# Layer normalisations moved between engines in a two-layer attention kernel, with the steps spread anew

**Profile.** How to read it: one execution, slowest core, us unless ns; L and a number is a source line. 1 busy time by engine, 2 the same in 40 slices (tenths; PEclk the granted TensorE clock), 3 DMA queues, 4 the chain that set the end, 5 groups by cost and what they waited for, 6 DMA issues and landing times.

```text
span 1029.0 us, 22505 instructions
## 1 busy us (share of the span) xinstructions
PE 813.6 (79%) x8548; PEld 382.5 (37%) x8548; DVE 711.1 (69%) x1762; ACT 563.3 (55%) x1197; POOL 377.9 (37%) x347
## 2 busy tenths in 40 slices
PE   6412777875798688889998788899887888999993
PEld 4201233332333234334443343444443434444442
DVE  7997666555435467767788677667767577888771
ACT  3400344433543354667666556776766686776782
POOL 4704477776767651443644312223001030000000
PEclk9755799987766888989999899999999999999996
DMA  7520112131122321121412321213232105121110
GB/s 254 209 102 2 39 40 58 40 81 39 21 60 82 105 63 41 41 62 42 152 54 57 88 82 41 73 32 133 75 98 70 43 22 186 43 92 35 52 35 22
DMA packets 63020, 73.68 MB, mean 72 GB/s; under 512 B 14513, under 2 KB 37568, under 8 KB 62912
## 3 DMA queue, kind: packets, MB, share of 16 engines
q1 hardware_dynamic: 54720, 71.20, 21.2%
q0 software_dynamic: 8192, 1.03, 2.1%
HBM read 29.81 MB, written 29.25 MB: 57 GB/s over the span
## 4 chain that ended last, share of the span: by engine, by line
PE 50%; DVE 19%; DMA 8%; ACT 7%; issue 6%; POOL 6%; SPq 4%; ACTq 0%; POOLq 0%; DVEq 0%
PE vbank L1215 14%; PE sbank L1204 13%; PE mbank L1188 12%; DVE mx_halves L1008 7%; DMA queries<-g_row 3%; POOL attention L653 3%; PE ybank L1149 3%; PE xbank L1228 2%; DMA att_in<-attention 2%; SPq L498 2%; DVE best_at L959 2%; ACT probs L728 2%; DVE best L958 2%; DVE stats L1040 2%; DVE left L961 2%
## 5 line engine op out<-in xcount | busy, mean ns | idle before, releaser
L1008 DVE TENSOR_REDUCE mx_halves<-mbank 128x1 f32<-128x512 f32 (+1 forms) x768 | 491.4, 684 | 175.7 <-PE mbank L1188 171.8
L728 ACT ACTIVATE probs<-sbank 128x512 f32<-128x512 f32 (+1 forms) x768 | 406.4, 565 | 208.4 <-PE sbank L1204 201.4
L1204 PE MATMUL sbank<-queries,keys 128*128 128x512 bf16 (+1 forms) x768 | 260.3, 390 | 37.5 <-ACT probs L728 19.3
L1215 PE MATMUL vbank<-probs,values 128*32 128x128 f32 (+1 forms) x6144 | 276.6, 285 | 5.5 <-ACT pv_sb L744 5.3
L1188 PE MATMUL mbank<-keys,queries 128*128 128x512 bf16 (+1 forms) x768 | 256.6, 414 | 22.7 <-DVE mx_halves L1008 15.1
L653 POOL DMA_INDIRECT attention<-o_sel,indices x128 | 139.4, 1089 | 241.1 <-DVE o_sel L1036 208.8
L1215 PEld LDWEIGHTS vbank<-probs,values 128*32 128x32 f32 x6144 | 141.1, 112 | 192.7 <-issue 140.8
L643 POOL DMA_INDIRECT q_sel<-q_tokens,indices x128 | 142.9, 1116 | 71.4 <-issue 37.7
L1188 PEld LDWEIGHTS mbank<-keys,queries 128*128 128x128 bf16 (+1 forms) x768 | 78.8, 114 | 110.7 <-DVE mx_halves L1008 33.4
L1204 PEld LDWEIGHTS sbank<-queries,keys 128*128 128x128 bf16 x768 | 68.4, 104 | 126.8 <-issue 43.9
L696 POOL TENSOR_TENSOR var<-mv,eps_t 128x8 f32<-128x8 f32 x12 | 2.5, 206 | 283.2 <-DVE mv L1043 283.1
(11 more groups left out here) (148 smaller groups left out, 632.6 us busy)
## 6 DMA issues: line engine op xcount, KB each, us to landing
keys<-k_parts SPq DMA_DIRECT2D x64, 192.0 KB, 2.7
k_parts<-k_part SPq DMA_DIRECT2D x36, 256.0 KB, 2.8
q_parts<-q_part SPq DMA_DIRECT2D x24, 256.0 KB, 2.8
queries<-q_parts SPq DMA_DIRECT2D x32, 192.0 KB, 3.3
values<-v_all SPq DMA_DIRECT2D x16, 256.0 KB, 3.0
values<-q_tokens_all SPq DMA_DIRECT2D x16, 256.0 KB, 3.2
k_parts<-q_part SPq DMA_DIRECT2D x12, 256.0 KB, 3.2
xT<-in_xT SPq DMA_DIRECT2D x4, 512.0 KB, 4.9
```

Of the source, the lines that this page charges most:

```text
L728: act.activation(probs[:, kt % RING, 0:L.nq], sbank[kt % 2][:, 0:L.nq], ACT.Exp, scale=L.scale).then_inc(exp_done, 1)
L1008: dve.tensor_reduce(mx2[0:w, u % 2, q, c:c + 1], mbank[h % M_BANKS][0:w, :], AX_X, ALU.max).then_inc(max_red, 1)
L1204: pe.matmul(sbank[kt % 2][:, 0:L.nq], keys[:, s, kt * P:kt * P + P], queries[:, s, q0:q0 + L.nq], start=True, stop=True).then_inc(score_mm, 1)
L1215: ins = pe.matmul(vbank[VW * g:VW * g + VW, 0:w], values[:, s, c:c + VW], probs[:, kt % RING, g * w:g * w + w], start=(kt == 0), stop=(kt ...
```

**Timings so far.**

| | before |
|---|---|
| time, median of 3 | 1028.24 us |
| the profiled execution's own time | 1030.79 us |
| its span in the profile | 1029.0 us |
| PE busy | 813.6 us (79%) |
| DVE busy | 711.1 us (69%) |
| ACT busy | 563.3 us (55%) |
| POOL busy | 377.9 us (37%) |
| mean granted TensorE clock | 0.884 |
| chain that ended last | PE 50%, DVE 19%, DMA 8%, ACT 7%, issue 6%, POOL 6%, SPq 4% |

**Reference program.**

```python
# x: (4, 1024, 128) f32
def _layernorm(x, axis=-1, eps=1e-05):
    m = jnp.mean(x, axis=axis, keepdims=True)
    v = jnp.var(x, axis=axis, keepdims=True)
    return (x - m) / jnp.sqrt(v + eps)

# layer 1: 16 heads of 8. The 204 queries with the largest norm attend; the other rows are zero.
Q, K, V = proj(Wq, bq), proj(Wk, bk), proj(Wv, bv)
_, top_idx = jax.lax.top_k(jnp.linalg.norm(Q, axis=2), 1024 // 5)
out_sel = softmax(Q_sel @ K.T * 8 ** -0.5) @ V
out_full = zeros.at[rows, top_idx].set(out_sel)
x = _layernorm(x + out_full @ Wo.T + bo)                  # the "first" norm
# layer 2: four segments e of 256 tokens; segment e uses the first m = 128 / 2**e columns
xn = _layernorm(x) * norm_w + norm_b                      # the "second" norm
q, k, v = per segment xn[..., :m] @ {q,k,v}_w[:, :m].T + {q,k,v}_b        # 8 heads of 16
attn_out = softmax(q @ k.T * 128 ** -0.5) @ v             # all 1024 queries
ffn = per segment attn_out[:, :, :m] @ o_w[:m, :m] + o_b[:m], zero above m, + x
x = _layernorm(x + ffn)                                   # the "third" norm
```

**Modification.** The norms of batches 1 to 3 (but for the second half of the last one) run whole on GpSimd with sums by halving. Those of batch 0 run on VectorE, as does the second half of the last norm, with GpSimd's power operation between; VectorE also takes batch 0's four subtractions that split queries and keys. ScalarE has no part in norms any more. The transposes `at` come one unit later in the mixed stretches, and the rest of the steps is spread anew. `att`, which holds layer 2's result of a batch, has two buffers. The last batch's units go through all heads for the first 512 tokens, then for the others, each with its own load; the first half's `ft`, `fo` and norm stand inside those units. In units of layer 1 inside the mixed stretches the orders of gather, turn and guard differ from before.

```diff
-             ("last", attention(L2, 3))]
+             ("last", attention(L2, 3)[0::2] + attention(L2, 3)[1::2])]
...
-def mixed_steps(b):
-    return [(1, 0, "at", 0, b), (1, 1, "at", 1, b), (2, 0, "y", 0, b), (2, 1, "y", 1, b), (3, 0, "norm1", 0, b),
-            (5, 0, "norm2", 0, b), (6, 0, "stats2", 0, b), (8, 0, "norm3", 0, b), (9, 0, "xt", 0, b), (9, 1, "xt", 1, b),
...
+    "second": [(3, 0, "at", 0, 0), (3, 1, "at", 1, 0), (3, 2, "y", 0, 0), (3, 3, "y", 1, 0), (3, 3, "stats1", 0, 0),
+               (4, 0, "stats1", 1, 0), (5, 0, "norm1", 0, 0), (5, 1, "stats2", 0, 0), (5, 2, "stats2", 1, 0), (6, 0, "norm2", 0, 0),
+               (6, 1, "xt", 0, 0), (6, 2, "xt", 1, 0), (6, 3, "q2", 0, 0), (7, 0, "q2", 1, 0), (7, 1, "k2", 0, 0),
...
+    "mix0": [(2, 0, "at", 0, 1), (2, 2, "at", 1, 1), (3, 0, "y", 0, 1), (3, 1, "y", 1, 1), (9, 0, "xt", 0, 1), (9, 1, "xt", 1, 1),
...
+    "mix1": [(2, 0, "at", 0, 2), (2, 2, "at", 1, 2), (3, 0, "y", 0, 2), (3, 1, "y", 1, 2), (5, 1, "ft", 0, 0), (6, 0, "ft", 1, 0),
+             (6, 1, "fo", 0, 0), (7, 0, "fo", 1, 0), (9, 0, "xt", 0, 2), (9, 1, "xt", 1, 2),
...
+             (13, 1, "k_second", 0, 2), (18, 0, "at", 0, 3), (18, 1, "at", 1, 3), (19, 0, "y", 0, 3), (19, 1, "y", 1, 3)],
+    "third": [(5, 0, "xt", 0, 3), (5, 1, "xt", 1, 3), (6, 0, "q2", 0, 3), (6, 1, "q2", 1, 3), (7, 0, "k2", 0, 3),
...
+    "last": [(4, 0, "ft", 0, 2), (4, 1, "ft", 1, 2), (5, 0, "fo", 0, 2), (6, 0, "fo", 1, 2), (11, 0, "ft", 0, 3), (13, 0, "fo", 0, 3)]}
-END_STEPS = [("ft", 0, B - 1), ("ft", 1, B - 1), ("fo", 0, B - 1), ("fo", 1, B - 1), ("norm4", 0, B - 1), ("norm5", 0, B - 1)]
+END_STEPS = [("ft", 1, B - 1), ("fo", 1, B - 1), ("stats3", 1, B - 1), ("norm3", 1, B - 1)]
...
+POOL_AT = {"second": [(5, "deviation", 0), (6, "deviation", 1)],
+           "mix0": [(1, "second_values", 0), (4, "norm1", 1), (5, "norm2", 1), (11, "q_rest", 1), (12, "k_rest", 1),
+                    (13, "q_last", 1), (14, "k_last", 1)],
+           "mix1": [(4, "norm1", 2), (5, "norm2", 2), (8, "norm3", 0), (11, "q_rest", 2), (12, "k_rest", 2),
...
+           "third": [(0, "norm1", 3), (1, "norm2", 3), (7, "q_rest", 3), (8, "q_last", 3), (8, "k_rest", 3), (9, "k_last", 3),
+                     (11, "norm3", 1)],
+           "last": [(6, "norm3", 2), (13, "norm3", 3)]}
...
-    if unit.layer.one or unit.v % 2 == 0:
+    if unit.layer.one or unit.v % 2 == 0 or unit.b == B - 1:
         LOADS.append([place])
...
-        att = sb("att", [P, TT, D])
+        att = [sb(f"att{i}", [P, TT, D]) for i in range(2)]
...
+            def row_sums(frm, to, n):          # GpSimd
+
+                w = D // 2
+                next_to(pool.tensor_tensor(sums_p[:, 0:n, 0:w], frm[:, :, 0:w], frm[:, :, w:2 * w], ALU.add))
+                while w > 2:
+                    w //= 2
+                    next_to(pool.tensor_tensor(sums_p[:, 0:n, 0:w], sums_p[:, 0:n, 0:w], sums_p[:, 0:n, w:2 * w], ALU.add))
+                next_to(pool.tensor_tensor(to, sums_p[:, 0:n, 0], sums_p[:, 0:n, 1], ALU.add))
+                next_to(pool.tensor_tensor(to, to, share_t[:, 0:n], ALU.mult))
+
+            def normalise(frm, to, n, rdy):    # GpSimd
+
+                mean, var, sq = mean_p[:, 0:n], var_p[:, 0:n], squares_p[:, 0:n, :]
+                row_sums(frm, mean, n)
+                next_to(pool.tensor_tensor(to, frm, mean.rearrange("p (t o) -> p t o", o=1).broadcast_to([P, n, D]), ALU.subtract))
+                next_to(pool.tensor_tensor(sq, to, to, ALU.mult))
+                row_sums(sq, var, n)
+                next_to(pool.tensor_tensor(var, var, eps_t[:, 0:n], ALU.add))
+                next_to(pool.tensor_tensor(var, var, power[:, 0:n], ALU.pow))
+                pool.tensor_tensor(to, to, var.rearrange("p (t o) -> p t o", o=1).broadcast_to([P, n, D]), ALU.mult).then_inc(rdy, 1)
...
-            def normalise(no, src, dst, rdy):  # ScalarE
-
-                act.wait_ge(rt_rdy, no + 1)
-                for t in range(TT):
-                    ins = act.activation(dst[:, t, :], src[:, t, :], ACT.Identity, bias=shift[:, t:t + 1],
-                                         scale=rstd[:, t:t + 1])
-                ins.then_inc(rdy, 1)
...
+            def normalise(t0, t1, src, dst, rdy):    # VectorE
+
+                frm, to, n = src[:, t0:t1, :], dst[:, t0:t1, :], t1 - t0
+                own(dve.tensor_tensor(to, frm, mv[:, t0:t1, 0:1].broadcast_to([P, n, D]), ALU.subtract))
+                each = rstd[:, t0:t1].rearrange("p (t o) -> p t o", o=1).broadcast_to([P, n, D])
+                dve.tensor_tensor(to, to, each, ALU.mult).then_inc(rdy, 1)
...
-                    if kt == 2:
+                    if kt == (6 if is_mixed(u) else 2):
                         for w in GATHERS.get(u, ()):
                             gather(w)
-                    if kt == 3 and u:
+                    if kt == (4 if is_mixed(u) else 3) and u:
                         turn_outputs(u - 1)
...
-                    if kt == 4:
+                    if kt == (2 if is_mixed(u) else 4):
                         turn_guard(u + 1)
```

More of the change, by code:

```diff
@@ L120 @@
 STEPS_AT = {
[4 rows of a table removed]
-               (6, 2, "k_first", 0, 0), (7, 0, "q_second", 0, 0), (7, 1, "v2", 0, 0), (7, 2, "k_second", 0, 0),
[5 rows of a table removed]
[L131 to L134, removed]
-def mixed_steps(b):
-    return [(1, 0, "at", 0, b), (1, 1, "at", 1, b), (2, 0, "y", 0, b), (2, 1, "y", 1, b), (3, 0, "norm1", 0, b),
-            (5, 0, "norm2", 0, b), (6, 0, "stats2", 0, b), (8, 0, "norm3", 0, b), (9, 0, "xt", 0, b), (9, 1, "xt", 1, b),
[L141 to L148, removed]
[4 rows of a table added]
+               (7, 1, "q_first", 0, 0), (7, 2, "q_rest", 0, 0), (7, 2, "k2", 1, 0), (7, 3, "q_second", 0, 0), (7, 3, "k_first", 0, 0),
+               (8, 0, "v2", 0, 0), (8, 0, "q_last", 0, 0), (8, 0, "k_rest", 0, 0), (8, 1, "k_second", 0, 0), (8, 1, "v2", 1, 0),
[4 rows of a table added]
+             (13, 1, "k_second", 0, 1)],
[6 rows of a table added]
+              (7, 0, "q_first", 0, 3), (7, 1, "k2", 1, 3), (8, 0, "v2", 0, 3), (8, 0, "q_second", 0, 3), (8, 1, "k_first", 0, 3),
+              (8, 1, "v2", 1, 3), (9, 0, "ft", 0, 1), (9, 1, "k_second", 0, 3), (10, 0, "ft", 1, 1), (10, 1, "fo", 0, 1),
+              (11, 0, "fo", 1, 1)],
+    "last": [(4, 0, "ft", 0, 2), (4, 1, "ft", 1, 2), (5, 0, "fo", 0, 2), (6, 0, "fo", 1, 2), (11, 0, "ft", 0, 3), (13, 0, "fo", 0, 3)]}
 FIRST_STEPS = [("v", 0, 0), ("v", 1, 0)], [("v", 0, 1), ("v", 1, 1)]
-END_STEPS = [("ft", 0, B - 1), ("ft", 1, B - 1), ("fo", 0, B - 1), ("fo", 1, B - 1), ("norm4", 0, B - 1), ("norm5", 0, B - 1)]
+END_STEPS = [("ft", 1, B - 1), ("fo", 1, B - 1), ("stats3", 1, B - 1), ("norm3", 1, B - 1)]
 STEPS = {}
@@ L155 @@
         STEPS.setdefault((START[stretch] + off, j), []).append((step_name, i, b))
[L158 to L166, removed]
@@ L169 @@
-DMAS_AT = {"second": [(1, "load_between", 0), (6, "store_x1", 0), (8, "store_q2", 0), (9, "store_k2", 0)],
[L170 to L175, removed]
+POOL_AT = {"second": [(5, "deviation", 0), (6, "deviation", 1)],
+           "mix0": [(1, "second_values", 0), (4, "norm1", 1), (5, "norm2", 1), (11, "q_rest", 1), (12, "k_rest", 1),
+                    (13, "q_last", 1), (14, "k_last", 1)],
+           "mix1": [(4, "norm1", 2), (5, "norm2", 2), (8, "norm3", 0), (11, "q_rest", 2), (12, "k_rest", 2),
+                    (13, "q_last", 2), (14, "k_last", 2)],
+           "third": [(0, "norm1", 3), (1, "norm2", 3), (7, "q_rest", 3), (8, "q_last", 3), (8, "k_rest", 3), (9, "k_last", 3),
+                     (11, "norm3", 1)],
+           "last": [(6, "norm3", 2), (13, "norm3", 3)]}
@@ new lines @@
+DMAS_AT = {"second": [(1, "load_between", 0), (6, "store_x1", 0), (8, "store_q2", 0), (9, "store_k2", 0)],
+           "mix0": [(0, "load_between", 1), (9, "store_x1", 1), (14, "store_q2", 1), (16, "store_k2", 1)],
+           "mix1": [(0, "load_between", 2), (1, "store_attention", 0), (3, "load_finish", 0), (9, "store_x1", 2),
+                    (13, "store_output", 0), (14, "store_q2", 2), (15, "store_k2", 2), (16, "load_between", 3)],
+           "third": [(1, "store_attention", 1), (5, "store_x1", 3), (6, "load_finish", 1),
+                     (10, "store_q2", 3), (11, "store_k2", 3), (15, "store_output", 1)],
+           "last": [(1, "store_attention", 2), (2, "load_finish", 2), (10, "store_output", 2), (12, "load_last_x1", 3)]}
@@ L212, with is_mixed @@
     LOADS_AT.setdefault(max(freed_at, wanted_at + (3 if first == START["mix0"] else 0), 0), []).append(l)
+def is_mixed(u):
+    return UNITS[u].layer.one and u > START["mix0"]
 def is_late(w):
@@ L244 @@
     guard = [("guard", u + 1)] if u + 1 < N else []
-    X_USES += gathers + turn + guard if UNITS[u].layer.one else guard + gathers + turn
+    X_USES += guard + turn + gathers if is_mixed(u) or not UNITS[u].layer.one else gathers + turn + guard
     for j in range(len(UNITS[u].layer.slot_kt)):
@@ L329, in build @@
         fin_tr = xT
```

(136 more changed lines are left out.)

31 lines of the change are left out of this document (7 added, 24 removed), and 15 rows, old and new, of the table STEPS_AT.

**Effect.** Change in run time: -7.1%.

The kernel as changed takes 957.48 us (median of four, 955.53 to 958.51) against 1030.22 us before in the same session: a ratio of 0.9295, 95% interval 0.9252 to 0.9338.

The account below looks back on a forecast made before the run. TensorE was taken to carry most of the chain from 400 to 980 us, stopped by other engines between layers. Gains of 22, 9, 12 and 8 us made 51, of which 42 were left: 986 us, between 966 and 1009.

Parts of the forecast that it names:

- VectorE's statistics: In the slots carrying a batch between layers, statistics hold 13 us of the chain; perhaps 9 us come back.
- the bursts of activations: Eight ScalarE activations in a row hold up the exponentials; nine bursts leave the middle, 9 x 2.5 = 22 us.
- the term for the transposes that come later, with the second buffer of `att`: Transposes a unit later hide most of four load waits of some 5 us: 12 us, with att's second buffer.
- VectorE's operations slowed by GpSimd: During GpSimd's wide passes g_part can take 1.31 us instead of 0.21; some 20 hits, partly hidden, cost 5 us.
- What is taken off the chain lets the next wait show: Along the chain, removed waits expose the next ones; with this, 42 of 51 us were left.
- the forecast's deduction: Reduction of the whole kernel's summed gains from 51 to 42 us, including slowed VectorE operations and newly exposed waits.
- The end: After the last units, 20.7 us become about 12.5 with half the tokens left, so 8 us are won.
- The costs that were feared: GpSimd norms of 15 us, transposes waiting a few us, slowed VectorE operations costing 5 us, and late last-batch loads.
- the strongest way to the other side: Last batch: late loads, 1 to 2 us per unit, and late norms, 8 us each, give 1040 us; slower 0.05.

**Why the time fell by 73 us and not by 42.**

**The main cause is that ScalarE no longer runs the norms.** With the nine norms that went to GpSimd put back on ScalarE and VectorE's statistics, in the new order of steps, the kernel took 987.5 instead of 957.5 us: 30 of the 73 us. With ScalarE's activations of those norms alone added, as work that nobody waits for, it took 984.4 us, 27 us more. Eight activations, 3.2 us in a row, stand ahead of the exponentials; TensorE runs out of score banks and stops, and behind five of the nine bursts it goes on at half clock. A burst costs 3.0 us of the end time in the mean, from nothing to 7 us by its place.

The forecast had 22 us for the bursts of activations (2.5 each) and 9 for VectorE's statistics, 31 together. That sum came out right, but in part by luck, since its split was wrong: the activations alone cost 27. It also took a burst for 3.8 us of work, eight times 481 ns, where the profile before has 12.7 us for 32 of them, 3.2 a burst. The 3 us between the two runs lie within their spread and are not the price of the statistics and the hand-over between engines, since with the norms back GpSimd's passes and what they cost VectorE are gone as well. That price stays open.

**The step that failed is the term for the transposes that come later, with the second buffer of `att`,** 12 us for four waits for a load, 3 us a wait; and then 9 us were taken off the sum of 51, 5 for VectorE's operations slowed by GpSimd and 4 as "What is taken off the chain lets the next wait show", for which the forecast had no row. That left 3 us for all of this, where the norms (30) and the end (10) leave some 33 of the 73 us.

- Two of the four waits alone, those of batches 1 and 2, are worth 13 us (their transposes put back one unit in the changed kernel: 970.1 us) to 17 us (moved one unit later in the kernel before: 1014.8 against 1031.4 us). That is 6 to 8 us a wait. TensorE's stop itself is smaller than forecast, 3.0 and 4.9 us before (the forecast had some 5 us for each of the four, and took the 6.96 us from a load's issue to its landing for the wait), and 2.9 us in the changed kernel with the early transposes. Its clock adds some 1.5 us: with matmuls in the wait it stayed at 1.00, and the work behind took 7.6 instead of 9.1 us. The 2 to 3 us that are left of each are not explained, but for one stop of 2.2 us in which later transposes wait for GpSimd's norm.
- The other two waits, of batches 0 and 3, were 3.6 and 3.4 us in the trace before and are gone after, and so are 4.5 us in which VectorE waited, in two places, for the store that frees the one `att` buffer. No run undid these, nor the spreading of the steps of batches 0 and 3. The stretches in which most of them lie won 20 us that no run brings back, as the next table shows.

| us, from the profiled runs | lead, second | mix0, mix1 | third | last | end |
|---|---|---|---|---|---|
| won by the change | 8.0 | 26.5 | 23.3 | 4.5 | 10.4 |
| lost again with the nine norms put back | -2.5 | 19.1 | 11.5 | 4.0 | 0.4 |
| lost again with the transposes of batches 1 and 2 put back | -0.8 | 13.8 | 0.2 | 0.1 | 0.0 |

In `third` 11.8 us and in `lead` and `second` 8.0 us are won by neither. In the mixed stretches the two losses make 33 us where 26.5 were won, so some 6 us there are counted twice or were paid back to something else: the one place where something like the forecast's deduction shows.

**The order of turns**, that is, at which score tile of a unit TensorE transposes ("turns") the gathered queries, differs inside the mixed stretches' units of layer 1. It is a part of the change that the forecast had no term for. With the old order the changed kernel took 973.3 us, 16 more (21 by the ratios), and in its profiled run the mixed stretches lost 13 us. The gathered queries are split by VectorE at the very time at which GpSimd now makes wide passes; turned at tile 2, TensorE waits for them, turned at tile 6, it seldom does. Most of this is a loss avoided and not a gain over the kernel before, whose GpSimd does no norms: in the profiled run of the changed kernel with the old order the four units concerned take 12.7 us more than with the new one, and in that of the kernel before with the later transposes, in the old order too, 5.5 us more. So by these traces 5 or 6 of the 73 us at most are its own. (The kernel before with the new order was not run.) Where the forecast put down 5 us for slowed operations of VectorE, at g_part, the place where they stop TensorE is the split of the queries. How much of the 16 us an undisturbed split would cost as well is not known.

**The end.** Forecast 8 us; the two traces show 10.4 (from the last unit's values to the end of the span, 22.0 before and 11.6 us after). No run undid it alone.

**The costs that were feared.** GpSimd's norm takes 16.5 us (585.7 to 602.2 us of the trace after), where 15 were estimated, and two in a row did not hold up the transposes behind them. The loads of the last batch, now one per unit, cost nothing to be seen: its unhindered units take 6.36 us in both traces. By the groups of both traces VectorE's operations between SBUF tiles take 25 us more in sum (15 in g_part, the splitting of the maxima, and 9 in the splitting of the gathered queries), and the reduce of the maxima, which reads PSUM, stays at 684 ns. How much of the 25 us lies on the path of the changed kernel was not isolated. A slower kernel by late loads and late norms, "the strongest way to the other side", did not come about.

**The sum as measured:** 30 us (norms), 13 to 17 (transposes of batches 1 and 2) and 10 (end, from the traces) make 53 to 57 of 73 us. The 16 to 20 us that are left fit the 20 us of the table that neither run brings back, and what brought them there, the steps of batches 0 and 3 or the second `att` buffer, stays open.

**What to carry to other kernels.**

When one engine paces the kernel and a second feeds it from two buffers, a block of work on the second that is longer than those buffers can cost nearly all of its length (3.0 of 3.2 us in the mean here), though the second engine is busy only 55% of the time. Single blocks cost from nothing to over twice their length, most where TensorE's clock fell behind the stop. Such a block can go to an idle engine even at five times the duration (16.5 against 3.2 us), if enough work lies between its input and its use (here two norms in a row had five units). Then look for small operations of VectorE that the newly busy GpSimd slows, and place what waits for them later. And judge an order of steps stretch by stretch: parts undone one at a time need not add up.

**What the runs showed of the hardware.**

- **VectorE beside GpSimd.** Beside a pass of GpSimd from SBUF to SBUF (595.72 to 597.61 us with the old order of turns) a 102x32 subtraction of VectorE took 1.92 us instead of 0.20, from 595.75 to the end of the pass; beside the next pass, of 1.26 us, a 102x64 cast took 1.34 instead of 0.23. Operations that read PSUM kept their time (att<-xbank,den 224 ns before and after). The Trainium skill, SBUF — State Buffer, section "SBUF: two separate sides", says that the two engines share a pair of ports, that it is locked for a whole instruction, and that VectorE needs it in a two-port mode, or, against a GpSimd operation that reads SBUF, when an operation has two SBUF inputs. By that rule the subtraction with two SBUF inputs waits and the reduce from PSUM does not; the traces agree.
- **TensorE's clock.** After stops of 1.9 to 4.9 us it ran at 0.50 of full speed (1.2 GHz) for the next 3 to 17 us, in the wait for the load and behind five of the nine bursts of activations alike. But not every stop does it: behind the 3.4 us in which the kernel before waits for batch 3's load (to 760.7 us) it stayed at 1.00, and so it did behind one burst's stop of 1.9 us and another's of 2.4. With matmuls in the wait it stayed at 1.00. The Trainium skill, TensorE: Matmul & The Clock Gate, section "What's actually happening", names activity as what releases the clock; the run with the filled wait agrees.
- **GpSimd's power.** On 8 columns it takes 1.67 us, nearly as much as a 128x1024 subtraction (1.90 us), and about 1.0 us on 4 columns.
- **Activations in a row overlap.** Eight of 128x128 with a mean of 484 ns each keep ScalarE busy for 3.2 us, not 3.9.
